# Two layers of attention and routed experts on one core: probabilities four items behind the maxima, and one half job per item

**Trace summary.** The page is one execution under the profiler, slowest core; times in us unless marked ns, Lnnn a source line. Parts: engine busy times, 40 slices in busy tenths (PEclk is TensorE's granted clock), DMA queues, the critical chain, the costliest instruction groups (busy, mean ns, idle before and its releaser), DMA issues. The chain is left out here.

```text
span 2364.8 us, 48963 instructions
## 1 busy us (share of the span) xinstructions
PE 1779.9 (75%) x15020; PEld 1377.7 (58%) x15020; DVE 1432.4 (61%) x4297; ACT 1141.1 (48%) x2875; POOL 1021.7 (43%) x1792
## 2 busy tenths in 40 slices
PE   4889889888982898038988888888850699999900
PEld 3556566566652898025565665665540589999800
DVE  3566565565553776436576566575651577777778
ACT  1565545554540776015664454454410577777600
POOL 4232333433312466042234465465466266666600
PEclk9998887898885999568998788788865789999955
DMA  2000100100014665730001111111124666666588
GB/s 78 1 2 19 37 24 28 47 20 33 28 37 158 220 184 159 293 130 1 1 19 49 35 67 60 40 58 56 52 103 165 213 207 190 188 188 192 160 323 321
DMA packets 152511, 247.45 MB, mean 105 GB/s; under 512 B 22128, under 2 KB 114032, under 8 KB 152304
## 3 DMA queue, kind: packets, MB, share of 16 engines
q1 hardware_dynamic: 120816, 157.46, 20.7%
q0 software_dynamic: 31488, 87.20, 10.0%
HBM read 129.56 MB, written 115.02 MB: 103 GB/s over the span
## 5 line engine op out<-in xcount | busy, mean ns | idle before, releaser
L472 ACT ACTIVATE l_attn_probs<-psum 128x512 f32<-128x512 f32 x640 | 363.9, 598 | 353.5 <-PE psum L926 350.3
L1238 POOL DMA_INDIRECT slot_results<-l_slots_y,l_slots_to_row x368 | 360.3, 979 | 266.7 <-ACT l_slots_y L1267 140.8
L570 DVE TENSOR_REDUCE l_attn_neg_max<-psum 128x1 f32<-128x512 f32 (+2 forms) x768 | 360.0, 507 | 77.7 <-PE psum L906 58.5
L926 PE MATMUL psum<-l_attn_qT,l_attn_kT 52*128 52x512 f32 (+3 forms) x1024 | 338.9, 401 | 0.0
L370 POOL DMA_INDIRECT slot_rows<-l_attn_xr,l_keep_place_u x288 | 282.7, 982 | 109.9 <-issue 80.1
L906 PE MATMUL psum<-l_attn_kT,l_attn_qT 50*128 50x512 f32 (+3 forms) x1024 | 322.8, 412 | 0.0
L352 POOL TENSOR_TENSOR l_attn_q_stack<-l_attn_q_stack,all_ones 128x64 f32<-128x64 f32 x256 | 79.2, 310 | 498.7 <-ACT l_attn_k_stack L423 498.7
L565 DVE TENSOR_REDUCE l_attn_neg_max<-psum 128x2 f32<-128x512 f32 x128 | 87.9, 687 | 312.5 <-PE psum L906 312.5
L887 PE MATMUL psum<-all_mask_rows,all_mask_sel 64*128 64x128 bf16 (+2 forms) x1280 | 195.5, 249 | 59.4 <-DVE l_attn_neg_max L570 54.3
L887 PE MATMUL psum<-all_mask_rowsT,all_mask_sel 64*128 64x128 bf16 (+2 forms) x1280 | 213.9, 252 | 19.5 <-issue 16.7
L75 PE MATMUL psum<-l_slots_w_hi,l_slots_xT_hi 128*128 x672 | 213.5, 318 | 13.5 <-issue 12.2
(11 more groups left out here) (202 smaller groups left out, 4748.3 us busy)
## 6 DMA issues: line engine op xcount, KB each, us to landing
l_slots_xg<-slot_rows SPq DMA_DIRECT2D x368, 132.0 KB
l_combine_yk<-slot_results SPq DMA_DIRECT2D x80, 512.0 KB, 10.7
l_slots_w_lo<-w_experts SPq DMA_DIRECT2D x32, 320.0 KB, 4.4
x_mid<-l_attn_x SPq DMA_DIRECT2D x16, 512.0 KB
l_combine_x<-x_mid SPq DMA_DIRECT2D x16, 512.0 KB, 11.4
slot_rows<-l_attn_empty SPq DMA_DIRECT2D x50, 132.0 KB, 1.8
l_slots_w_lo<-w_experts SPq DMA_DIRECT2D x16, 384.0 KB, 4.9
slot_results<-l_slots_y,l_slots_to_row POOLq DMA_INDIRECT x368, 2.4
```

The costliest lines, as they stand in the source:

```text
L472: act.activation(probs[:, grp % 2, i, :], psum[:, PROBB + n % 3, :], ACT.Exp, scale=float(HD) ** -0.5).then_inc(probs_ready, 1)
L570: ins = dve.tensor_reduce(neg_max[:, t, head:head + 1], bank[:, col:col + w], X, ALU.max, negate=True)
L926: ins = pe.matmul(bank[:, col:col + w], stack_rows(kT, head, ROWS_ALL, t * P, (t + 1) * P), stack_rows(qT, head, ROWS_ALL, t * P, SEQ), st ...
L1238: pool.indirect_dma_start(keep.ys[0:NS * P + KC * NT * P], bass.IndirectOffsetOnAxis(to_row[:, n:n + 1], 0), y[:, n % YRING, :], None).the ...
```

**Starting point.**

| what | value |
|---|---|
| time, median of 3 runs | 2370.83 us (2367.35 to 2375.9) |
| the profiled execution's own time | 2366.74 us |
| its span | 2364.8 us, 48963 instructions |
| TensorE matmuls busy | 1779.9 us (75% of the span) |
| TensorE weight loads busy (overlap the matmuls) | 1377.7 us (58%) |
| VectorE busy | 1432.4 us (61%) |
| ScalarE busy | 1141.1 us (48%) |
| GpSimd busy | 1021.7 us (43%) |
| DMA | 247.45 MB, mean 105 GB/s |

**Task.**

```python
x = x + attn(layernorm(x))      # 16 heads of 16, causal; layer 0 adds a linear distance bias
x = x + moe(layernorm(x))       # layer 0: 16 experts, 2 per row, and a shared one; layer 1: 32 experts, up to 8 per row

scores = einsum('bhqd,bhkd->bhqk', q, k) / sqrt(HD)      # + bias in layer 0
attn = softmax(where(causal, scores, -inf), axis=-1)
ctx = einsum('bhqk,bhkd->bhqd', attn, v)                 # then @ Wo + bo

probs = softmax(xt @ Wr.T)                               # routing
topk_val, topk_idx = top_k(probs, TOPK)                  # weights normalised over the chosen experts
y = (silu(xt @ Wg[e]) * (xt @ Wu[e])) @ Wd[e]            # weighted sum over the experts e of a row
```

**Patch.** The loop over a group's 10 items takes everything that stood ahead of it. In item i TensorE computes maxima scores i of group G + 1 and then the transposed scores of the item that lies four back (`LAG = 4`), which in the first four items belongs to the group before. Transposes of stacks, maxima, rows and contexts, the projection and the weighting of the values are cut into halves or quarters, of which an item carries mostly one; a work bank is filled and read singly, and the order of the jobs in the banks is laid out anew to match. Values of group G - 1 (before: G - 2) are weighed in items 6 to 9. The routing's logits and counts go to the bank of the weighted values instead of the work banks (for the last two batches to the banks of the maxima), its VectorE steps are cut finer and spread over more items, the counting moves from a batch's second group to its third, row statistics are taken a batch earlier, and the scatters of a batch are cut 7, 8, 8, 5 of 28 instead of even quarters. Some buffers are shared or dropped (not shown), and the raw contexts get a fifth slot.

```diff
--- before.py
+++ after.py
@@ -81,39 +81,51 @@
 
 def work_jobs(NG):
 
-    both = (0, 1)
-    jobs = [("rows", 0)] + [("qkv", 0, t) for t in range(TG)] + [("stack", G, u) for G in (0, 1) for u in (0, 1)]
+    def both(*job):
+        return [(job, 0), (job, 1)]
+
...
-             ("proj", NG - 1), ("counts", NG - 2), ("routed", NG - 1), ("logits", NG - 1), ("counts", NG - 1)]
-    return [(job, {"logits": (0,), "counts": (1,)}.get(job[0], both)) for job in jobs]
+            more = G + 2 < NG * (H // 4)
+            if grp == 0:
+                jobs += both("max", G)
+                jobs += both("stack", G + 2, 0) + both("stack", G + 2, 1) if more else []
+                jobs += both("rows", b + 1) if b < NG - 1 else []
+            if grp == 1:
...
+                jobs += both("proj", b - 1) if b >= 1 else []
+                jobs += both("max", G)
+                jobs += both("stack", G + 2, 0) + both("stack", G + 2, 1) if more else []
+                jobs += both("routed", b - 1) if b >= 1 else []
+    return jobs + contexts(NG - 1, range(TG)) + both("ctxT", NG - 1) + both("proj", NG - 1) + both("routed", NG - 1)
 
...
+        LAG = 4
+        CHUNKS = (0, 7, 15, 23, 28)
...
+            def scatter(r, part):
                 pool.wait_ge(sem["places_ready"], r + 1)
-                for c in range(part * COLS // parts, (part + 1) * COLS // parts):
+                for c in range(CHUNKS[part] * COLS // CHUNKS[-1], CHUNKS[part + 1] * COLS // CHUNKS[-1]):
                     col = r * COLS + c
                     pool.indirect_dma_start(keep.xs_flat, bass.IndirectOffsetOnAxis(keep.place_u[:, col:col + 1], 0),
                                             xr[:, r % RRING, c // K, :], None).then_inc(scattered[r % RRING], 16)
...
+            def exp_scores(s):
+
+                if s >= 0:
+
+                    act.wait_ge(scores_ready, s + 1)
+                    act.activation(probs[:, s // ITEMS % 2, s % ITEMS, :], psum[:, PROBB + s % 3, :], ACT.Exp,
+                                   scale=float(HD) ** -0.5).then_inc(probs_ready, 1)
 
...
-                        act.activation(qT[:, 2 * grp + u, :], psum[:, WORK + u, :], ACT.Copy).then_inc(work_read[u], 1)
+                    ahead = not last or grp < 2
                     for i in range(ITEMS):
-                        n = grp * ITEMS + i
...
-                            split_hi(G + 3, (grp + 3) % GROUPS, b + 1 if grp == 1 else None)
+                        exp_scores(G * ITEMS + i - LAG)
+                        if i == 0 and G >= 2:
+                            copy_ctxT(G - 2)
+                        if i == 0 and grp != 1 and not (last and grp >= 1):
+                            split_hi(G + 3, (grp + 3) % GROUPS)
+                        if grp == 0:
+                            if i in (2, 3):
+                                copy_maxima(G, i - 2)
+                            if i == 4 and b >= 2:
+                                exps(b - 2)
+                            if i in (4, 5, 6, 7) and ahead:
+                                copy_stacks(G + 2, i // 6, i % 2)
+                            if i in (8, 9) and not last:
...
-            def norm_contexts(b, half):
-
-                for u in range(2):
-                    dve.wait_ge(work_ready[u], ready(u, "ctx", b, half))
-                    dve.reciprocal(inv_sum[:, 2 * half + u, :], psum[:, WORK + u, HD:BANK:VW])
-                dve.drain()
...
+            def norm_contexts(b, t):
+
+                dve.wait_ge(work_ready[t % 2], ready(t % 2, "ctx", b, t))
+                dve.reciprocal(inv_sum[:, t, :], psum[:, WORK + t % 2, HD:BANK:VW])
+                dve.drain()
+                dve.tensor_tensor(ctx_n[:, t, :].rearrange("p (h d) -> p h d", h=H),
+                                  psum[:, WORK + t % 2, :].rearrange("p (h d) -> p h d", h=H)[:, :, 0:HD],
+                                  inv_sum[:, t, :].unsqueeze(2).to_broadcast([P, H, HD]),
+                                  ALU.mult).then_inc(work_read[t % 2], 1)
+
...
-                        if not (last and grp == 3):
+                        if more:
                             row_maxima(b, G + 1, nxt, i)
+                        if grp == 0 and first and not last:
+                            if i == 0:
+                                row_sums(b + 1, tiles)
+                            if i == 1:
+                                row_stats(b + 1)
+                        if grp == 0 and not last and i in (4, 6):
+                            normalise(b + 1, tiles[i - 4:i - 2])
                         if grp == 0 and b >= 2:
-                            if i == 4:
+                            if i == 0:
+                                transposed_lo(sem["rT_hi_ready"], (b - 2) * DC)
+                            if i == 3:
                                 shift_logits(b - 2)
+                            if i == 5:
+                                softmax_rows(b - 2)
                             if i == 7:
...
-
-                                dve.wait_ge(v_copied, b + 1)
-                            if i in (2, 3, 4, 5):
-                                copy_qkv(b + 1, i - 2)
-                        if grp == 1 and b >= 2 and i == 7:
-                            find_places(b - 2)
-                        if grp == 2 and not first:
-                            if i == 4:
-                                transposed_lo(cT_hi_ready, (b - 1) * DC)
+                                copy_experts(b - 2)
+                            if i == 2:
...
+                        if grp == 2 and not first and i in (0, 1, 4, 5):
+                            norm_contexts(b - 1, i if i < 2 else i - 2)
+                        if grp == 2 and b >= 2:
+                            if i == 3:
+                                add_counts(b - 2)
+                            if i == 6:
+                                mark_places()
+                            if i == 7:
+                                find_places(b - 2)
+                        if grp == 2 and not first and i in (8, 9):
+                            transposed_lo(cT_hi_ready, (b - 1) * DC, (i - 8,))
+                        if grp == 3 and not first:
+                            if i in (0, 1):
...
+            def transpose_stacks(G, u_pair, u):
+
+                pe.wait_ge(stack_ready, G + 1)
+                transpose_pair((q_stack, k_stack)[u], u, 2 * (G % GROUPS) + u_pair, "stack", G, u_pair)
+
+            def stacks_copied(G, u_pair):
+                for c in range(2):
+                    pe.wait_ge(work_read[c], free(c, "stack", G, u_pair) + 1)
+
+            def transpose_maxima(G, u):
 
                 pe.wait_ge(max_ready, G + 1)
-                for u in range(2):
-                    transpose_pair(q_stack, u, 2 * grp + u, "max", G)
+                transpose_pair(q_stack, u, 2 * (G % GROUPS) + u, "max", G)
+
+            def maxima_copied(G, u):
+                pe.wait_ge(work_read[u], free(u, "max", G) + 1)
 
...
+            def prob_scores(s):
+
+                if s < 0:
+                    return
+                grp, i = s // ITEMS % GROUPS, s % ITEMS
+                if s >= 3:
+
+                    pe.wait_ge(probs_ready, s - 2)
                 pieces = prob_item(i)
...
+            def weigh_values(b, G, grp, kt):
+
+                if kt == 0:
                     values_free(b, G)
-                for kt in key_tiles:
-                    for j in range(4):
-                        ins = pe.matmul(psum[VW * j:VW * (j + 1), CTXB, kt * P:SEQ], v[:, kt, 4 * grp + j, :],
-                                        probs_of(grp, j, kt), start=(kt == 0), stop=(kt == TG - 1),
-                                        tile_position=(0, VW * j))
-                if key_tiles[-1] == TG - 1:
+                for j in range(4):
...
                 for grp in range(GROUPS):
                     G = b * GROUPS + grp
                     nxt = (grp + 1) % GROUPS
-                    weigh = not (first and grp < 2)
-                    values = (b if grp >= 2 else b - 1, G - 2, (grp - 2) % GROUPS)
+                    more = not (last and grp == 3)
                     ahead = not last or grp < 2
-                    if ahead:
-                        transpose_stacks(G + 2, 0)
-                    if weigh:
-                        weigh_values(*values, (0,))
-                    if ahead:
-                        transpose_stacks(G + 2, 1)
-                    if weigh:
-                        weigh_values(*values, (1, 2, 3))
-                    transpose_maxima(G, grp)
-                    if not (last and grp == 3):
-                        max_scores(G + 1, nxt, 0)
                     for i in range(ITEMS):
-                        if i + 1 < ITEMS and not (last and grp == 3):
-                            max_scores(G + 1, nxt, i + 1)
-                        if i == 0:
-
-                            for c in range(2):
```

(138 more changed lines are left out.)

434 lines of the change are left out of this document (236 added, 198 removed).

**Effect.** Change in run time: -7.4%.

The changed kernel takes 2191.47 us (2185.42 to 2201.74), the kernel before beside it 2369.09 us: 0.9256 of the time, with a 95% interval of 0.9234 to 0.9279, or 178 us less. The profiled execution of the changed kernel has a span of 2199.9 us, 164.9 us less than that of before.

The account below looks back on a forecast made before the run. TensorE was taken as the fullest engine in the attention loops, its idle time and lower clock limiting the win. Terms 37 + 22 + 35 = 94 us off 2371 gave 2277; predicted 2275 us, range 2185 to 2365.

Parts of the forecast that it names:

- the waits on the maxima: TensorE's waits on the maxima in both layers' attention loops, 20.8 + 24.0 us, expected to halve: 22 us.
- smaller waits: Smaller waits in the attention loops, mentioned but left out of the 37 us for half context jobs and transposed rows.
- the clock: Attention loops: fewer holes give back a quarter of the lower clock's estimated 140 us loss, 35 us.
- a sentence about the lag: Attention loops: probabilities four items behind alone take no work off TensorE but let VectorE get ahead; no separate size.
- Waits on contexts and transposed rows: Attention loops: an item or more between producer and consumer removes waits of 10.4 + 8.0 and 19.0 us, 37 us.
- the idle term: Waiting expected to leave TensorE's path in the attention loops: 37 us on contexts and rows plus 22 us on maxima.
- The tails, forecast 0: Slot stages, combining and last scatters: said to do the same work, so nothing was counted there.
- The rival: Attention loops: in-order TensorE stalls 0.44 us in all 640 items, 282 us; about 2519 us at worst; slower 0.15.

**Why the prediction was right in direction and too small.**

The changed kernel took 2191 us where 2275 us was forecast: 178 us less than before, not 96, and 6.5 us above the lower bound of the forecast range. The direction, the engine that bounds and the main mechanism (fewer waits of TensorE, and some clock back) held. Of the sum, the waits on the maxima were much too small, smaller waits were left out, the clock came close partly by chance, and a sentence about the lag was wrong.

- **The main cause.** TensorE stood waiting at the edges of the groups and behind half-done chains, with other jobs ready behind the waiting one: of its 119 waits on the maxima in the kernel before, the transposed scores behind had their bank free before the wait began in 112, and none started before it ended (counted in the trace). In the two attention stages its idle time fell from 156 to 47 us. That is 109 us of the 165 us by which the profiled spans differ. The higher clock and the better overlap of the scores took 39 us off its busy time, and the shorter tails 18 us.
- **It takes both halves of the change.** With the lag kept and the transposes of the stacks and the weighting put back in one block ahead of the items, the kernel took 2354.9 us, 0.5% under the kernel before. With the spread kept and the lag set to 0 it took 2341.8 us, and 2314.9 us with the maxima reordered, so that the two scores of an item lie in different halves of TensorE's rows again. So the gain of 7.4% is not a sum of the two. The block leaves VectorE idle ahead of the maxima as before (144.0 us in 480, 141.6 in the kernel before). Without the lag and with the maxima reordered, TensorE waits about 1 us at most group starts for the last maxima (21.8 us in 500).
- **The lag by itself was said to take no work off TensorE and to let VectorE get ahead.** The second part was wrong: with the block in place the lag left VectorE as idle ahead of the maxima as before. The first part overlooked that the new loop shortens TensorE's work: ahead of it one item of maxima scores and one of transposed scores in each group ran alone, and now all ten items of a group pair two scores in different halves of the rows. Counted in the traces, over four batches of layer 0, 186 of 256 maxima matmuls started within 130 ns of a transposed one before, and 239 after; the time with any score running fell from 25.3 to 21.5 us a batch. This is not the lag's doing alone: in the two kernels with only one half of the change, the block with the lag and the spread with lag 0 and reordered maxima, it was 224 to 229 of 256 and 22.4 to 23.3 us. How much of the 39 us of busy time this is, beside the clock, was not separated.
- **Waits on contexts and transposed rows, forecast 37 us.** Right in kind, and a little low. Over both stages these waits fell from 52.7 to 9.3 us, which is 43 us; those on contexts went to nothing, those on transposed rows to a half. With the contexts alone put back the kernel took 2244.1 us, 53 us more than the changed kernel; 14.0 us of waiting came back in 500 us of layer 0 alone.
- **Waits on the maxima, forecast to halve for 22 us.** This was the step that failed on size. Over both attention stages they fell from 53.0 us (25.2 + 27.8) to 14.1 us, which is 39 us. The forecast took its waits from stretches shorter than the stages (540 of 621 and 560 of 642 us) and gave no reason for the half. That spread jobs give VectorE time to finish a bank in nearly every item, and not only at the edges, fits the run with the block, where 28.7 us of these waits were back in 500 us. Together with smaller waits that the forecast named but left out, the idle term was 59 us where 109 us was measured.
- **The clock, forecast 35 us.** Close to the 39 us by which the busy time fell, but partly by chance. The forecast took back a quarter of the clock's loss; by its own measure (one minus the granted clock, times the length) the loss in the two stages fell from 157 to 68 us, more than a half. The 39 us also hold the better overlap, and are net of the 131 matmuls that moved in, most of them from the tails. That holes cost clock was shown apart: filling three holes of each batch in the kernel before with unused matmuls made it 39 us faster (2329.8 us), with 236 us at the lower level instead of 313.
- **The tails, forecast 0.** They were 9 us shorter in each layer, and TensorE had 9.0 and 7.3 us less work in them: 64 matmuls of each tail, the routing logits of one batch and half of the weighting that stood there among them, now run ahead of the stage's last exponential. So most of this gain is work that moved into the attention stages, where it is counted in the busy time. No run put it back.
- **The rival, a stall of 0.44 us in each of 640 items.** It did not come: TensorE waited for a bank of the maxima 48 times in both attention stages, 14.1 us in all, and all its idle time there was 47 us.

Not tried: undoing the finer cut of the routing steps on VectorE, or of the scatters, each by itself.

**What to carry to other kernels.**

On an engine that holds ready jobs behind a waiting one, as TensorE did in 112 of 119 waits here, a lag between producer and consumer is worth little if the jobs behind it are still in one block (14 us of the 178 here), and a spread of the jobs is worth less if one chain still ends at the loop's edge (54 us): count the waits of both kinds and do both. Price each hole twice where a trace shows the granted clock falling behind it: matmuls that filled 52 us of waiting gave 39 us back in this kernel. Ask, too, which waits a better balanced loop takes away inside the items and not only at the edges. When two streams of small matmuls are reordered, keep neighbours in different halves of the rows; the same work with neighbours in the same half cost 308 us here.

**What the runs showed of the hardware that was not expected.**

- The maxima scores (50 rows) and the transposed scores (52 rows) of an item ran side by side in the changed kernel, where their operands lie in different halves of the partitions, and one after the other in the kernel with both in the same half: 0.52 against 0.93 us for an item at a granted 1.00, and 0.87 against 1.63 us at 0.50 (medians).
- Being busy did not by itself keep TensorE at the higher clock here. With all scores in one half it was idle for 0.05 us in 382 us, and the granted clock was 0.84; the changed kernel, idle for 21.5 of 556.6 us in layer 0, had 0.94.
- In the changed kernel the granted clock falls seven times in each attention stage, about once a batch, each time during or within 1.1 us behind the routing's matmuls of 16 columns (32 in layer 1), though TensorE had waited for only 0.1 to 0.8 us of the 5 us before. In the kernel with all scores in one half all 14 falls of the two stages come there too, at most 1.5 us behind, but the clock stays low for 7 to 41 us each time, where it is 3 to 14 us in the changed kernel. In the kernel before it fell 24 and 22 times, three to four times a batch.
